# A four-layer graph network on one core: PSUM banks dealt to products in TensorE's order, and node groups spread over five sweeps

## What was changed

Banks no longer belong to slots. A `Ring` gives each product (a step of a slot that TensorE writes) an interval of a turn, from its matmul to its last reader as the chain's nominal times have them, and fits these intervals into the banks; before a product TensorE waits for the reader of the product that had the bank last. Two products of one group can so be in flight at once: `xc` no longer waits for ScalarE to have emptied `upd_h`, `eT` not for `tT`, the edge streams' `tT` not for the reader of `sT`; their places in the chains move. The first four sweeps hold ten edge and node groups in flight (8, 7, 7 and 7 before), the fifth six edge and two node groups (7 and 0). Node groups are dealt 50, 50, 36, 42 and 18 (52, 68, 39, 37 and 0). The 18 groups of the fifth sweep are transposed back by TensorE and written by an indirect scatter from a list of rows, which the block before that sweep makes: rows that the edges write are left out. The index streams keep or change their slots: `src_found` 4 (4), `rank` 3 and 3 (3 and 4), `hist` 2 (4). Two turns of each sweep are unrolled ahead of the loop (one before).

```diff
+class Ring:
+    def __init__(self, banks):
+        self.banks, self.emptied, self.home, self.turn = banks, {}, {}, {}
+    def deal(self, streams):
+        arcs = []
+        for s in streams:
+            if s.ring is not self:
+                continue
+            whole = sum(time for _, _, time in s.chain)
+            ends, at = {}, 0.0
+            for who, step, time in s.chain:
+                ends[who, step] = (at, at + time)
+                at += time
+            for b in range(s.slots):
+                for step, (engine, _, reader) in self.emptied[s].items():
+                    first = ends["pe", step][0] / whole + (b + s.phase) / s.slots
+                    last = ends[engine, reader][1] / whole + (b + s.phase) / s.slots
+                    arcs.append((first % 1.0, last - first, int(first), s, b, step))
+        arcs.sort(key=lambda arc: (arc[0], arc[4]))
+        for start, pick in itertools.product(range(len(arcs)), (max, min)):
+            users = [[] for _ in self.banks]
+            for arc in arcs[start:] + arcs[:start]:
+                at, length = arc[0], arc[1]
+                fit = [n for n, row in enumerate(users)
+                       if all((at - a) % 1.0 >= other and (a - at) % 1.0 >= length for a, other, *_ in row)]
+                if not fit:
+                    break
+                users[pick(fit, key=lambda n: min([(at - (a + other)) % 1.0 for a, other, *_ in users[n]],
+                                                  default=1.0))].append(arc)
+            else:
+                break
+        else:
+            raise ValueError("more products at a time than banks")
+        for row in users:
+            row.sort(key=lambda arc: (arc[0], arc[4]))
+        for n, row in enumerate(users):
+            for place, (_, _, back, s, b, step) in enumerate(row):
+                self.home[s, step, b] = self.banks[n]
+                self.turn[s, step, b] = (row, place, back)
+    def bank(self, s, step, b):
+        return self.home[s, step, b]
+    def take(self, pe, s, step, k, b):
+        row, place, back = self.turn[s, step, b]
+        i, at = k + back, place
+        while True:
+            at -= 1
+            if at < 0:
+                at, i = len(row) - 1, i - 1
+            if isinstance(i, int) and i < 0:
+                return
+            _, _, back, other, c, product = row[at]
+            if not isinstance(i, int) or 0 <= i - back < other.iters(c):
+                _, counts, reader = self.emptied[other][product]
+                pe.wait_ge(*counts.done(reader, i - back, c))
+                return
...
-                place = at / whole + b / s.slots
+                place = at / whole + (b + s.phase) / s.slots
...
+    iteration(1)
+    if table and full > 3:
+        with eng.Fori(2, full) as i:
             iteration(i)
-    for i in range(max(1, full) if full > 2 else 1, whole + 1):
+    for i in range(max(2, full) if full > 3 else 2, whole + 1):
...
+            for ring in {s.ring: None for s in streams if s.ring}:
+                ring.deal(streams)
...
-        def dense_stream(part, lanes, banks, start, groups):
+        def dense_stream(part, lanes, ring, start, groups, listed_rows=False):
...
+            def pool_part(pool, step, k, b):
+                wait_alone(pool, *IX.all(k, b))
+                wait_alone(pool, *AC.done("out", k, b))
+                for j in range(J):
+                    scatter(pool, out, o_idx[b], rows(xr[b], j), j, SC.sem[b], limit=N - 1)
...
-                bank = banks[b]
+                ring.take(pe, me, step, k, b)
+                bank = ring.bank(me, step, b)
                 if step == "upd_h":
                     pe.wait_ge(*DV.done("xT", k, b))
                     ins = features(bank, (W["upd_x"], xT[b]))
                 elif step == "xc":
-                    pe.wait_ge(*AC.done("upd_h", k, b))
+                    pe.wait_ge(*DV.done("xT", k, b))
                     ins = features(bank, (centre, xT[b]))
                 elif step == "upd_o":
-                    pe.wait_ge(*AC.done("xc", k, b))
+                    pe.wait_ge(*AC.done("upd_h", k, b))
...
+                elif step == "out":
+                    pe.wait_ge(*DV.done("x4", k, b))
+                    ins = to_rows(bank, xT[b])
...
-            chain = [("sp", "load", 3), ("dve", "xT", .9), ("pe", "upd_h", 1), ("act", "upd_h", .9),
-                     ("pe", "xc", 1), ("act", "xc", .9), ("pe", "upd_o", 1), ("dve", "z0", .9), ("act", "sq0", .9),
+            chain = [("sp", "load", 6), ("dve", "xT", .9), ("pe", "upd_h", 1), ("pe", "xc", .4), ("act", "upd_h", .6),
+                     ("act", "xc", .6), ("pe", "upd_o", 1), ("dve", "z0", .9), ("act", "sq0", .9),
...
+            if listed_rows:
+                chain += [("pe", "out", .5), ("dve", "x3", .5), ("act", "out", .9), ("pool", "scatter", 6), ("act", "x3_squares", 3)]
+            else:
+                chain += [("dve", "out", .9), ("sp", "out", 0), ("dve", "x3", .9), ("act", "x3_squares", 3)]
...
-                    pe.wait_ge(*AC.done("tT", k, b))
...
+            ring.emptied[me] = {**{n: ("act", AC, n) for n in ("tT", "eT", "msg_h", "msg", "upd_h", "upd_o")},
+                                "upd_rows": ("dve", DV, "z0")}
...
-                    pe.wait_ge(*DV.done("weighted" if gcn else "agg", k, b))
...
-            chain += [("dve", "weighted", .9)] if gcn else []
-            chain += [("dve", "agg", 1.5), ("pe", "tT", .5)]
-            chain += [("dve", "self", .9), ("dve", "scaled", .8)] if gcn else [("act", "tT", .5), ("dve", "mean", .8)]
+            chain += [("pe", "tT", .5)]
+            chain += [("dve", "weighted", .9)] if gcn else [("act", "tT", .6)]
+            chain += [("dve", "agg", 1.5)]
+            chain += [("dve", "self", .9), ("dve", "scaled", .8)] if gcn else [("dve", "mean", .8)]
...
-        dense_shares = (52, 68, 39, DG - 159)
-        dense_from = [sum(dense_shares[:n]) for n in range(4)]
+        dense_shares = (50, 50, 36, 18, DG - 154)
+        dense_from = [sum(dense_shares[:n]) for n in range(5)]
         with ExitStack() as part:
-            sweep(message_stream(part, lanes[0:4], bank[0:4]),
-                  dense_stream(part, lanes[4:8], bank[4:8], dense_from[0], dense_shares[0]),
-                  src_found_stream(part, lanes[8:12]))
+            ring = Ring(bank)
+            sweep(message_stream(part, lanes[0:5], ring),
+                  dense_stream(part, lanes[5:10], ring, dense_from[0], dense_shares[0]),
+                  src_found_stream(part, lanes[11:15]))
...
-            sweep(edge_stream(part, lanes[0:3], bank[0:3], 1),
-                  dense_stream(part, lanes[3:7], bank[3:7], dense_from[1], dense_shares[1]),
-                  rank_stream(part, lanes[7:10], 0, LO_CHUNKS, spare))
+            ring = Ring(bank[0:BANKS - 1])
+            sweep(edge_stream(part, lanes[0:5], ring, 1),
+                  dense_stream(part, lanes[5:10], ring, dense_from[1], dense_shares[1]),
+                  rank_stream(part, lanes[11:14], 0, LO_CHUNKS, spare))
...
-            sweep(edge_stream(part, lanes[0:4], bank[0:4], 2),
-                  dense_stream(part, lanes[4:7], bank[4:7], dense_from[2], dense_shares[2]),
-                  hist_stream(part, lanes[7:11], 1, HI_CHUNKS))
+            ring = Ring(bank)
+            sweep(edge_stream(part, lanes[0:6], ring, 2),
+                  dense_stream(part, lanes[6:10], ring, dense_from[2], dense_shares[2]),
+                  hist_stream(part, lanes[11:13], 1, HI_CHUNKS))
         bin_bases(1, HI_CHUNKS)
         with ExitStack() as part:
-            sweep(edge_stream(part, lanes[0:4], bank[0:4], 3),
-                  dense_stream(part, lanes[4:7], bank[4:7], dense_from[3], dense_shares[3]),
-                  rank_stream(part, lanes[7:11], 1, HI_CHUNKS, spare))
+            ring = Ring(bank[0:BANKS - 1])
+            sweep(edge_stream(part, lanes[0:5], ring, 3),
+                  dense_stream(part, lanes[5:10], ring, dense_from[4], dense_shares[4]),
+                  rank_stream(part, lanes[11:14], 1, HI_CHUNKS, spare))
...
+                sp.dma_start(taken[:], slot_of[late_row:late_row + late_groups * GR, :]
+                             .rearrange("(g c) a -> g (c a)", c=GR)).then_inc(slots_in, 16)
...
+                dve.wait_ge(counted, 1)
+                nc.vector.tensor_copy(place_f[:], place[:])
+                dve.wait_ge(slots_in, 16)
+                link(dve, nc.vector.tensor_scalar(taken_f[:], taken[:], 0.0, float(OOB), ALU.is_ge, ALU.mult))
+                link(dve, nc.vector.tensor_tensor(place_f[:], place_f[:], taken_f[:], ALU.add))
+                nc.vector.tensor_copy(place[:], place_f[:]).then_inc(places_ready, 1)
...
-            sweep(edge_stream(part, lanes[many], bank[many], 4))
+            ring = Ring(bank)
+            sweep(edge_stream(part, lanes[0:6], ring, 4),
```

(47 more changed lines are left out.)

75 lines of the change are left out of this document (52 added, 23 removed).

## The computation

```python
edge_index = jnp.stack([src, dst])
x = _layernorm(x + _L0_gnn_ref(x, edge_index, edge_attr_128, ...))  # messages relu(cat(src, dst, edge) @ W1) @ W2, summed by dst, MLP, layernorm
x = _layernorm(x + _L1_gnn_ref(x, edge_index, ...))   # two SAGE layers: mean over in-edges @ W_l + b + x @ W_r
x = _layernorm(x + _L2_gnn_ref(x, edge_index, edge_weight, ...))  # two GCN layers, degree-scaled sums over in-edges and the node itself
x = _layernorm(x + _L3_gnn_ref(x, edge_index, ...))   # batch norm over all nodes, attention over out-edges, relu
```

## Where the time went without the edit

| | |
|---|---|
| time, median of 3 runs | 5966.52 us (5961.31 to 5968.87) |
| the profiled execution | 5975.87 us, span 5973.9 us, granted TensorE clock 0.867 of full |
| busy, share of the span | PE 79%, PEld 39%, DVE 68%, ACT 53%, POOL 49% |

### Profiler output for the unedited kernel

The page is one execution under the profiler, slowest core; times in us unless marked ns, Lnnn a source line. Parts: engine busy times, 40 slices in busy tenths (PEclk is TensorE's granted clock), DMA queues, the critical chain, the costliest instruction groups (busy, mean ns, idle before and its releaser), DMA issues. The chain is left out here.

```text
span 5973.9 us, 72134 instructions
## 1 busy us (share of the span) xinstructions
PE 4743.9 (79%) x14238; PEld 2344.1 (39%) x14238; DVE 4047.7 (68%) x8591; ACT 3160.5 (53%) x6373; POOL 2907.1 (49%) x2807
## 2 busy tenths in 40 slices
PE   4999899999959999998677777677775776677675
PEld 1444344444423333433233333233332554444443
DVE  4888588888857777776455666688885444355554
ACT  2777566666636666666455666344443333344443
POOL 4666544444413333332222221455554777677776
PEclk9999899999979999999888999799998555666666
DMA  3878745555435555554656664566665666222221
GB/s 91 173 174 179 148 103 109 113 111 111 102 66 125 123 129 127 119 128 88 152 146 161 161 158 120 137 149 151 155 151 147 194 189 193 72 62 62 62 62 48
DMA packets 1634314, 753.94 MB, mean 126 GB/s; under 512 B 1365925, under 2 KB 1369014, under 8 KB 1633997
## 3 DMA queue, kind: packets, MB, share of 16 engines
q1 hardware_dynamic: 1546366, 625.86, 45.2%
q0 software_dynamic: 87808, 126.63, 8.4%
HBM read 520.15 MB, written 235.15 MB: 126 GB/s over the span
## 5 line engine op out<-in xcount | busy, mean ns | idle before, releaser
L505 POOL DMA_INDIRECT edge_sr<-table,edge_s_idx x784 | 809.5, 1032 | 1116.5 <-DMA edge_s_idx<-src_row 850.1
L533 PE MATMUL bank<-dense__hT,ones 128*128 128x512 f32 x1568 | 876.5, 651 | 116.9 <-ACT dense__hT L1065 114.1
L510 POOL DMA_INDIRECT record<-rank_rec,rank_rank x392 | 419.4, 1070 | 900.1 <-DVE rank_rank L820 794.8
L1065 ACT ACTIVATE dense__hT<-dense__z 128x512 f32<-128x512 f32 x784 | 491.5, 627 | 591.3 <-DVE dense__z L1093 587.6
L1068 ACT ACTIVATE dense__inv<-bank,eps 128x512 f32<-128x512 f32 x784 | 529.8, 680 | 280.0 <-PE bank L533 279.5
L1093 DVE SCALAR_TENSOR_TENSOR dense__z<-bank,centred_col,dense__xc 128x512 f32<-128x512 f32 x588 | 435.5, 741 | 194.8 <-PE bank L533 189.4
L533 PEld LDWEIGHTS bank<-dense__hT,ones 128*128 128x128 f32 x1568 | 289.7, 203 | 523.5 <-ACT dense__hT L1065 364.2
L533 PE MATMUL bank<-dense__xT,w_upd_x 128*128 128x512 f32 x392 | 231.7, 675 | 239.0 <-DVE dense__xT L1084 238.7
L1084 DVE STREAM_TRANSPOSE dense__xT<-dense__xr 128x512 f32<-128x512 f32 x196 | 138.7, 708 | 327.8 <-DMA dense__slot<-slot_of 327.3
L505 POOL DMA_INDIRECT msg_tr<-in_x_dram,msg_t_idx x196 | 189.7, 968 | 323.2 <-DMA msg_t_idx<-dst_gather_idx 272.5
L533 PE MATMUL bank<-dense__xc,w_gcn 128*128 128x512 f32 x392 | 226.5, 662 | 89.7 <-DVE dense__xc L1097 88.2
(11 more groups left out here) (325 smaller groups left out, 11932.6 us busy)
## 6 DMA issues: line engine op xcount, KB each, us to landing
dense__xr<-in_x_dram SPq DMA_DIRECT2D x784, 64.0 KB
dense__slot<-slot_of SPq DMA_DIRECT2D x196, 256.0 KB
edge_tr<-table SPq DMA_DIRECT2D x196, 256.0 KB
edge_mask<-edge_rows SPq DMA_DIRECT2D x196, 256.0 KB
edge_scale<-edge_rows SPq DMA_DIRECT2D x196, 256.0 KB
out_dram<-dense__xr SPq DMA_DIRECT2D x780, 64.0 KB, 2.0
hist_dig<-digit SPq DMA_DIRECT2D x98, 256.0 KB, 3.7
table<-chain_h SPq DMA_DIRECT2D x98, 256.0 KB
```

Of the source, the lines that this page charges most:

```text
L505: pool.indirect_dma_start(out=rows_out, out_offset=None, in_=source, in_offset=bass.IndirectOffsetOnAxis(ap=idx[:, j:j + 1], axis=0)).then ...
L510: pool.indirect_dma_start(out=target, out_offset=bass.IndirectOffsetOnAxis(ap=idx[:, j:j + 1], axis=0), in_=rows_in, in_offset=None, **mor ...
L533: ins = nc.tensor.matmul(target[:], weight[:], xT[:], start=(n == 0), stop=(n == len(terms) - 1))
L1065: ins = nc.scalar.activation(hT[b][:], z[b][:], ACT.Square)
```

## On the chip

Run time went down by 3.0%.

The changed kernel takes 5792.47 us (5790.27 to 5793.73) against 5967.69 before: ratio 0.9703, 95% interval 0.9685 to 0.9721. The profiled execution spans 5788.5 us at a granted TensorE clock of 0.880 (0.867 before).

A forecast was written before the change was run, and what follows sets the result against it. The prediction took the first sweep as bound by TensorE work, the second to fourth largely by node-group latency, the fifth by GpSimd. Terms 0, -180, -90, +15 and +110 sum to -145 us: 5820 us, range 5650 to 5930.

The forecast's parts named there:

- Turns times the length of a turn, and fewer turns with more in flight: Five changed sweeps: length is turns times turn length; more groups in flight shorten latency-bound ones; second -180 us, third -90.
- Index streams with too few slots leave turns without node work: Second to fourth sweeps: seven extra rank turns cost 112 us in the second, sixteen histogram turns about 110 in the third.
- The first sweep is bound by work, so nothing to gain: First sweep, TensorE busy 93%: two fewer node groups, some -30 us, against three turns of `src_found` alone: 0.
- The fourth sweep, +15 us: Fourth sweep: takes five more node groups and has the same rank tail as the second: +15 us.
- The fifth sweep is bound by GpSimd, +110 us: Last edge sweep, GpSimd at 1.35 us an operation: 18 node groups add 72 scatters, 97 us, plus some latency: +110.
- Dealing and reordering at no cost: Bank dealing and chain order in the sweeps: the prediction has no term for either and gives no size.
- The errors of the first, second and third sweeps: Measured against the terms for these sweeps, which were 0, -180 and -90 us.

## Review

### Why the prediction was right

The forecast was 5820 us, faster, by 145 us; measured were 5792 us and 175. What makes the kernel faster is the number of groups in flight. With the banks dealt, the new order and all else kept, but the old slots (seven or eight edge and node groups in flight, index streams as before) and the old shares of node groups, the kernel took 6211 us, 4.0% more than before the change; with the new slots and shares it took 5792, 3.0% less, although these bring the turns with index work alone. With one number of the order put back (a node group's nominal load time at 3 in place of 6, which moves steps in the table and no work) the two took 1.5% more and 3.2% less (6072 and 5768 us). With the products of a group one after another again, in the chains' old order, they took 0.9% more and 2.5% less (6022 us with load time 3, 5821 with 6, so that number differs in this pair as well). So the new slots and shares are worth some 417, 280 and 200 us in three orders. Slots and shares were changed together in these pairs; of the shares only the 18 groups of the fifth sweep were moved by themselves, which changed nothing (5797 us).

Dealing the banks brought no gain without more groups: that is the run of 6022 us. It is not the dealing alone, as it keeps two other edits of the changed kernel, node groups half a slot later in every engine's order and a second unrolled turn, and which of the three costs the 0.9% is open. What the dealing is needed for is read from the code: it lets ten groups share eight banks (seven beside a rank stream), where each slot had a bank of its own. No run has ten groups without it.

How ten groups do it is seen in what the order of steps costs. Each engine does its steps in one fixed order; where VectorE stands for a TensorE product that comes late, everything behind it is late, and TensorE then stands for that. With four message and four node groups VectorE stood 226 us in a 1000 us stretch for the messages' transposes, and TensorE 131 us for the node groups' transposes on VectorE, behind them; the first sweep took 1322 us. The load time at 3 brought it to 1028 us with no other edit. With five and five groups and the same chains the first of these waits was 23 us in 700 and the second was gone, and the same edit moved the sweep by 50 us only, 966 to 1016, and no sweep by more. Order still counts with ten: products one after another moved the fourth sweep by 63 us. With the new order TensorE was busy in all 650 us of a stretch of that sweep, with 2.84 matmul records a us against 2.62 before. The Trainium skill, page "PSUM — Partial Sum Buffer", section "Engine vs sequencer instructions", says that ScalarE's, VectorE's and GpSimd's queues are strict FIFO and that matmuls start in program order; the trace agrees, as VectorE's 5.46 us wait held back a transpose that needed nothing of TensorE. The Trainium skill, page "Perfetto Trace Analysis", section "Matmul Optimizations", advises to use all eight PSUM banks; here the first sweep, with eight slots, used all eight before too, and it was 52 us longer with the same eight dealt by product and the node groups half a slot later, so use of the banks was not what it lacked.

Point by point:

- **Turns times the length of a turn, and fewer turns with more in flight.** Right. In the second sweep 2148 matmul records in 650 us, at 248 a turn, are 75 us a turn (forecast 78); in the third 1284 in 500 us at 192 are 75 (forecast 74). Before they were 64 and 68 us with seven groups a turn: ten groups lengthen a turn by 17% and 10%, so much of a turn had been latency, as the forecast held.
- **Index streams with too few slots leave turns without node work.** Right, and the costliest thing left in the kernel. The rank streams' seven extra turns held TensorE near idle for 130 us in the second sweep and 130 in the fourth (forecast 112 each). The histogram's sixteen took 4.7 to 4.8 us each, 75 us (forecast 110), since VectorE stands only some 1.6 us of a turn for the load of 5.2: the rest of it overlaps the other slot's counts. With five slots for these streams in place of three and two the kernel took 5539 us, 254 less than the changed kernel.
- **The first sweep is bound by work, so nothing to gain.** Mis-sized, 0 against -70 us. TensorE's 93% (95% in steady state) was not the limit: in steady state it went to 100%, and the matmul records per us rose by 8%, from 2.62 to 2.84, more than the busy share. The 50 us with `src_found` alone at the end were there as forecast.
- **The fourth sweep, +15 us.** Mis-sized, +62. Of the 47 us that the forecast lacks, the rank turns are 18 (130 us for 112) and the ten turns with edge and node groups some 30. A full one took 82 us, with no engine at its limit (TensorE 86%, VectorE 83%). With one product of a group at a time again, in the old order, it was 73 us and the sweep took 838 instead of 901 us. So the new order and the products side by side, which no run separates, cost here all that the sweep lost against before.
- **The fifth sweep is bound by GpSimd, +110 us.** The mechanism was right, the size +157. The 72 scatters at 1.41 us are 101 us (forecast 97; its 1.35 us an operation is the mean of the gathers' 1.39, the only row it shows, and the scatters' 1.32). The latency, for which the forecast left 13 us, was mis-sized: most of the rest is the end of the sweep, where GpSimd stands 51 us before the last 12 scatters while the last node groups run nearly alone. Moved into the fourth sweep, the same 18 groups cost 165 us there and save 165 here, 5797 us in all: their place does not matter.
- **Dealing and reordering at no cost.** Taken for free without a word, and wrong with the old slots: 0.9% for the dealing with the half-slot shift, and 1.5% and 4.0% with the new order on top, at load times 3 and 6.

The errors of the first, second and third sweeps (-70, -26 and -36) and of the fourth and fifth (+47 and +47) leave -39 us. That the sum came nearer than its largest terms is luck: errors of -133 and +94 us cancel.

### What to carry to other kernels

In a software pipeline with fixed orders count the turns of every stream: the one with the fewest slots per group sets how many turns the sweep has, and its last turns run alone. Giving small side streams the slots to match was worth more here (254 us) than the whole change (175). Before a reordering is judged good or bad, try it with more groups in flight: with seven or eight, one nominal number moved a sweep by 294 us; with ten, by 50. Sharing a buffer more finely paid here through the groups that it lets in, and not by itself. And a run that is meant to test one part of a change has to take back the others, small shifts of the order too.

### What was not expected of the hardware

TensorE's granted clock fell to 0.51 to 0.53 of full in the stretches in which only index work ran (17 us of matmuls in 130), that is to the lower of its levels of 1.2 and 2.4 GHz for nearly all of the time, and stood at 1.00 in the 650 us in which TensorE was busy throughout. In the fifth sweep it was 0.54 with edges alone and 0.84 with 18 node groups beside them, yet the sweep was not shorter for it: GpSimd's 1.33 to 1.41 us an operation stayed the limit.
